# Embedding-interaction kernel: VectorE block transposes and zero-padded copies in place of TensorE transposes and 64-row products

## The chip, the cores and the metric

One core of a Trainium2 chip runs the whole program. The metric is device time in microseconds (us). Engines are named as in the profile: PE is TensorE, PEld its weight load, DVE is VectorE, ACT is ScalarE, POOL is GpSimd, SP is SyncE. The kernel before took 541.88 us as the median of 3 runs (541.75 to 543.47).

## What is computed

For each of 2048 samples, 26 rows of 64 floats are fetched from an embedding table, one for each field, and a 27th row is made from the price. All pairs of the 27 rows are multiplied (351 dot products), a small MLP turns the price row into 64 more numbers, and two more layers give one score. All is float32.

```python
emb = emb_tables[arange(26)[:, None], x_cat]             # 26 x 2048 rows of 64
dense_embed = price[:, None] @ Wp + bp                    # 2048 x 64
feats = concatenate([transpose(emb, (1, 0, 2)), dense_embed[:, None, :]], axis=1)
gram = einsum('bid,bjd->bij', feats, feats)
interactions = gram[:, IU, JU]                            # 351 pairs
h = relu(dense_embed @ W1 + b1)
dense_out = relu(h @ W2 + b2)
t = relu(concatenate([interactions, dense_out], axis=1) @ Wt1 + bt1)
out = (t @ Wt2 + bt2)[:, 0]
```

## The kernel before

The 2048 samples are 16 tiles of 128, one sample to a partition. The program is written by engine, with semaphores; each engine runs its instructions in the order in which they stand.

**POOL** fetches. `gather` (L198 to L202) issues one indirect DMA for one field of one tile: 128 rows of 256 bytes into 64 columns of `gathered`, which has room for two tiles (`BUFFERS = 2`). That makes 26 a tile and 416 in all. Fields go in two chunks (14 and 12). Ahead of each chunk, POOL waits until the same chunk of the tile before has landed and until PE has transposed the chunk whose place it overwrites (L209 to L216):

```python
for c, (f0, f1) in enumerate(CHUNKS):
    if t > 0:
        pool.wait_ge(chunk_gathered[c], 16 * (f1 - f0) * t)
```

**PE** transposes each pair of fields (`transpose_chunk`, 13 a tile) into `ps_trans`. DVE and ACT copy the chunk from there into `feats` (`evacuate_chunk`, L151), which holds one feature column to a partition: 64 partitions for each half of the samples, 32 slots to a sample. ACT writes the price row into slot 0 (`dense_slots`, L239). Then `gram_round` makes the products in two rounds: a matmul takes four samples of one half (64 x 128) as both operands and gives 128 x 128, of which only the four 32 x 32 blocks on the diagonal are wanted. DVE and ACT pick these out of PSUM with copies of 32 x 112 (`evacuate_gram`, L141) into `gram`.

**Batches.** Tiles 0 to 3, 4 to 7, 8 to 11, 12 to 13, 14 and 15 are batches. Once a batch is complete, `top_layer` (L481, L489) and `score` (L497) run on up to 512 columns, between the chunks of the next tile.

**The last tile** is gathered in four chunks of 8, 8, 8 and 2 fields, laid out so that half of its samples are complete after two chunks. Its products go in four rounds, and PE runs matmuls whose result nobody reads (`keep_warm`, L404) between them.

A float32 matmul stands in the profile as two records.

Of the kernel before, what the change touches and what calls it, by code (L numbers as in the profile page):

```python
# [7 lines left out]
BM1, BM2, TM1 = 128, 64, 256  # L8
P = 128
# [9 lines left out]
ROUNDS = 2  # L19
RG = GROUPS // ROUNDS  # L20
SLABS = -(-SLOTS // GROUP)
BANK = 512
CHUNKS = [(0, 14), (14, 26)]
NC = len(CHUNKS)

LAST = TILES - 1
LAST_CHUNKS = [(0, 8), (8, 16), (16, 24), (24, 26)]
LAST_ROUNDS = 4
LAST_RG = GROUPS // LAST_ROUNDS

# [11 lines left out]
WP, BP, B1, B2, BT1, WT2, BT2 = 0, 1, 2, 3, 4, 6, 8  # L42
CONSTS = 9


def rec_kernel(nc, price, x_cat, table, consts, w1, w2, wt1_pairs, wt1_dense, out):
# [3 lines left out]
    with ExitStack() as ctx:  # L50
# [18 lines left out]
        gathered = sb("gathered", [P, BUFFERS * ROW])  # L69
        feats = sb("feats", [P, HALF, PAD])  # L70
# [3 lines left out]
        price_bc = sb("price_bc", [P, BATCH])  # L74
        dense = sb("dense", [D, WIDE * P])
# [8 lines left out]
        def const(col, part=slice(0, P)):  # L84
            return consts_sb[part, col:col + 1]

        ps_gram = pb("ps_gram", [P, 4 * BANK])
        ps_trans = pb("ps_trans", [P, 2 * BANK])
# [8 lines left out]
        price_loaded = sem("price_loaded")  # L97
        pairs_loaded = sem("pairs_loaded")
# [3 lines left out]
        chunk_gathered = [sem(f"chunk_gathered{c}") for c in range(NC)]  # L102
        last_gathered = [sem(f"last_gathered{c}") for c in range(len(LAST_CHUNKS))]
        chunk_transposed = [sem(f"chunk_transposed{c}") for c in range(NC)]
        last_transposed = sem("last_transposed")
# [19 lines left out]
        gram_to = gram[:, :].rearrange("p (w j n h g s) -> p w n h g j s", w=2, j=SLABS, n=WIDE, h=2, g=GROUPS, s=GROUP)  # L125
        gram_from = ps_gram[:, :].rearrange("p (h g s j c) -> p h g s j c", h=2, g=RG, s=GROUP, j=PAD // GROUP, c=GROUP)
        last_from = ps_gram[:, :].rearrange("p (r h g s j c) -> p r h g s j c", r=2, h=2, g=LAST_RG, s=GROUP,
                                            j=PAD // GROUP, c=GROUP)
# [5 lines left out]
        def evacuate_gram(copy, t, r, quads):  # L134

            n = batch_of[t]
            rg = LAST_RG if t == LAST else RG
            source = last_from[:, r % 2] if t == LAST else gram_from
            for s in quads:
                for c in range(GROUP):  # L140
                    last = copy(gram_to[QUAD * c:QUAD * (c + 1), n % 2, t - BATCHES[n][0], :, rg * r:rg * (r + 1), :, s],  # L141
                                source[QUAD * s:QUAD * (s + 1), :, :, s, 0:SLABS, c])
            return last

        def evacuate_chunk(copy, c, q):

            f0, f1 = CHUNKS[c]
            n = (f1 - f0) // 2
            src = ps_trans[:, 0:n * P].rearrange("p (k h b) -> p h b k", k=n, h=2)
            for h in range(2):  # L150
                last = copy(feats[D * h:D * (h + 1), :, 1 + f0 + q:f1 + q:2], src[D * q:D * (q + 1), h, :, :])  # L151
            return last

        def evacuate_unit_chunk(copy, c, kk):

            f0, f1 = LAST_CHUNKS[c]
            src = ps_trans[:, BANK * (c % 2):BANK * (c % 2 + 1)].rearrange("p (m q h b) -> p m q h b", m=BANK // P, q=2, h=2)
# [14 lines left out]
        def _(sp):  # L172
            sp.dma_start(raw_idx[:, 0:FIELDS], x_cat[:, 0:FIELDS]).then_inc(first_idx_loaded, 16)
            sp.dma_start(raw_idx[:, FIELDS:], x_cat[:, FIELDS:]).then_inc(idx_loaded, 16)
            sp.dma_start(price_bc[:, :], price.rearrange("(o b) -> o b", o=1).to_broadcast([P, BATCH])).then_inc(price_loaded, 16)
            sp.dma_start(wt1p_sb[:, :], wt1_pairs).then_inc(pairs_loaded, 16)
# [6 lines left out]
        def _(pool):  # L183
# [36 lines left out]
            pool.wait_ge(chunk_transposed[1], LAST - 1)  # L220
            for c, (f0, f1) in enumerate(LAST_CHUNKS):
                if c == 2:
                    pool.wait_ge(chunk_transposed[0], LAST)
                for f in range(f0, f1):
                    gather(LAST, f, last_gathered[c])

        @block.scalar
        def _(act):
# [6 lines left out]
            act.wait_ge(feats_zeroed, 1)  # L235
# [6 lines left out]
            def odd_fields(c, t):  # L242

                act.wait_ge(chunk_transposed[c], t + 1)
                evacuate_chunk(nc.scalar.copy, c, 1).then_inc(trans_evac_act, 1)

            def odd_last(c):
                act.wait_ge(last_transposed, c + 1)
                evacuate_unit_chunk(nc.scalar.copy, c, 1).then_inc(trans_evac_act, 1)

            def gram_round(r, t):
                act.wait_ge(gram_done, ROUNDS * t + r + 1)
                evacuate_gram(nc.scalar.copy, t, r, (2, 3)).then_inc(gram_evac_act, 1)
# [336 lines left out]
```

## Time and profile before

| | |
|---|---|
| median of the runs | 541.88 us |
| the profiled execution: its own time, its span | 542.26 us, 540.4 us |
| POOL busy | 393.9 us (73%) |
| PE busy, its weight loads | 246.9 us (46%), 179.4 us (33%) |
| ACT busy | 169.8 us (31%) |
| DVE busy | 146.0 us (27%) |
| the 416 gathers | 13,312 packets, 13.66 MB, 30.6% of the DMA engines' span |
| mean granted TensorE clock | 0.706 of full speed |

Busy time counts instructions while they run. The gap between two gathers on POOL is not counted as busy, so 73% does not mean that POOL has 27% to spare. The chain of waits follows the work that ended last back to the start, and its shares say which engine set the end.

### The profile page before, as it was taken

What the parts mean: (1) busy time and instruction counts of PE and PEld (TensorE: products, weight loads), DVE (VectorE), ACT (ScalarE), POOL (GpSimd) and SP (SyncE); (2) the same over time, 40 slices, a digit from 0 to 9 for tenths busy, and PEclk for the clock granted to TensorE, in tenths of its full rate; (3) what the DMA queues carried; (4) which work ended last, traced back from release to release, by engine and by line L of the source; (5) the groups of instructions that cost most, each with busy time, mean ns of one, the idle gap of its engine ahead of it and who ended that gap; (6) DMA issues with size and microseconds to landing.
All of it is one profiled execution on the core that took longest, in us unless ns stands there. A gap on an engine that the chain in (4) does not pass through costs nothing.

```text
span 540.4 us, 4362 instructions
## 1 busy us (share of the span) xinstructions
PE 246.9 (46%) x1496; PEld 179.4 (33%) x1496; DVE 146.0 (27%) x358; ACT 169.8 (31%) x405; POOL 393.9 (73%) x425
## 2 busy tenths in 40 slices
PE   0116133240579515134249823315136960566785
PEld 0104133240534305133244323305134440554664
DVE  3005033040331504133040331403233051332453
ACT  0125123041241603233042351503224052242563
POOL 6777777777777777777777777777777777777750
PEclk9999566555679857555576985755566896678599
DMA  6233332333333333333333333333333332332110
GB/s 187 26 27 27 27 28 27 26 27 26 26 28 26 26 26 28 26 26 28 26 27 27 27 26 26 28 26 27 26 27 27 25 29 26 26 28 27 27 22 2
DMA packets 14360, 16.26 MB, mean 30 GB/s; under 512 B 7169, under 2 KB 7425, under 8 KB 14209
## 3 DMA queue, kind: packets, MB, share of 16 engines
q0 software_dynamic: 13312, 13.66, 30.6%
q1 hardware_dynamic: 578, 2.19, 1.1%
q8 instruction: 12, 0.20, 0.1%
q10 hardware_dynamic: 448, 0.14, 0.1%
q14 instruction: 10, 0.08, 0.1%
HBM read 15.95 MB, written 0.01 MB: 30 GB/s over the span
## 4 chain that ended last, share of the span: by engine, by line
POOL 63%; issue 22%; DMA 6%; PE 6%; ACT 2%; DVE 1%; POOLq 0%
POOL gathered L200 63%; DMA gathered<-in_table,row_idx 6%; PE ps_gram L458 2%; PE ps_mlp L489 2%; ACT gram L141 1%; PE ps_trans L404 1%; DVE gram L141 1%; PE ps_mlp L497 0%; PE ps_mlp L481 0%; PE ps_trans L421 0%; DMA raw_idx<-in_x_cat 0%; ACT feats L166 0%; ACT scores L281 0%; PE ps_mlp L443 0%; PE ps_mlp L448 0%
## 5 line engine op out<-in xcount | busy, mean ns | idle before, releaser
L200 POOL DMA_INDIRECT gathered<-in_table,row_idx x416 | 392.8, 944 | 127.9 <-issue 122.5
L421 PE MATMUL ps_trans<-ident,gathered 128*128 128x128 f32 x208 | 46.1, 386 | 222.7 <-DMA gathered<-in_table,row_idx 222.7
L458 PE MATMUL ps_gram<-feats 64*128 64x128 f32 x1024 | 104.8, 384 | 61.0 <-ACT gram L141 41.1
L141 ACT COPY gram<-ps_gram 32x112 f32<-32x112 f32 (+1 forms) x272 | 97.9, 360 | 107.4 <-PE ps_gram L458 104.6
L141 DVE COPY gram<-ps_gram 32x112 f32<-32x112 f32 (+1 forms) x272 | 97.2, 357 | 116.6 <-PE ps_gram L458 113.3
L458 PEld LDWEIGHTS ps_gram<-feats 64*128 64x128 f32 x1024 | 97.8, 289 | 75.4 <-issue 52.9
L421 PEld LDWEIGHTS ps_trans<-ident,gathered 128*128 128x128 f32 x208 | 35.7, 201 | 233.6 <-issue 233.4
L151 ACT COPY feats<-ps_trans 64x448 f32<-64x448 f32 (+1 forms) x60 | 34.1, 568 | 194.8 <-PE ps_trans L421 194.4
L151 DVE COPY feats<-ps_trans 64x448 f32<-64x448 f32 (+1 forms) x60 | 36.7, 612 | 202.8 <-PE ps_trans L421 202.4
L489 PE MATMUL ps_mlp<-gram,wt1p_sb 128*128 128x512 f32 (+2 forms) x168 | 61.7, 528 | 2.9 <-ACT gram L141 2.9
L489 PEld LDWEIGHTS ps_mlp<-gram,wt1p_sb 128*128 128x128 f32 x168 | 32.7, 228 | 33.9 <-issue 29.5
L370 DVE TENSOR_SCALAR top<-ps_mlp,consts_sb 128x512 f32<-128x512 f32 (+2 forms) x6 | 3.4, 573 | 68.2 <-PE ps_mlp L489 68.2
L239 ACT ACTIVATE feats<-price_bc,consts_sb 64x64 f32<-64x64 f32 x32 | 15.6, 488 | 0.7
L481 PE MATMUL ps_mlp<-dense_out,wt1d_sb 64*128 64x512 f32 (+2 forms) x24 | 14.0, 672 | 1.8 <-ACT dense_out L271 1.8
L276 ACT ACTIVATE top<-ps_mlp,consts_sb 128x512 f32<-128x512 f32 (+2 forms) x6 | 3.3, 545 | 29.3 <-PE ps_mlp L489 29.3
L151 ACT ACT_TABLE_LOAD x1 | 1.3, 1283 | 25.3 <-PE ps_trans L421 25.3
L497 PE MATMUL ps_mlp<-top,consts_sb 128*1 128x512 f32 (+2 forms) x24 | 8.5, 478 | 1.0 <-DVE top L370 1.0
L481 PEld LDWEIGHTS ps_mlp<-dense_out,wt1d_sb 64*128 64x128 f32 x24 | 4.8, 247 | 6.5 <-issue 4.2
L404 PE MATMUL ps_trans<-wt1p_sb,ident 128*128 128x256 f32 x24 | 6.1, 391 | 0.0
L443 PE MATMUL ps_mlp<-dense,w_sb 64*128 64x512 f32 (+2 forms) x12 | 5.4, 533 | 1.5 <-ACT scores L281 1.5
L166 ACT COPY feats<-ps_trans 64x256 f32<-64x256 f32 (+2 forms) x10 | 4.4, 444 | 3.3 <-PE ps_trans L421 3.1
L281 ACT ACTIVATE scores<-ps_mlp,consts_sb 1x512 f32<-1x512 f32 (+2 forms) x6 | 3.2, 535 | 6.5 <-PE ps_mlp L497 6.5
(24 smaller groups left out, 34.9 us busy)
## 6 DMA issues: line engine op xcount, KB each, us to landing
gathered<-in_table,row_idx POOLq DMA_INDIRECT x416, 3.3
price_bc<-in_price SPq DMA_DIRECT2D x1, 1024.0 KB, 5.4
wt1p_sb<-in_wt_pairs SPq DMA_DIRECT2D x1, 896.0 KB, 7.9
raw_idx<-in_x_cat SPq DMA_DIRECT2D x1, 195.0 KB, 2.6
w_sb<-in_w ACTq DMA_DIRECT2D x2, 32.0 KB, 5.1
wt1d_sb<-in_wt_dense ACTq DMA_DIRECT2D x1, 64.0 KB, 7.8
raw_idx<-in_x_cat SPq DMA_DIRECT2D x1, 13.0 KB, 1.7
consts_sb<-in_consts ACTq DMA_DIRECT2D x1, 4.5 KB, 1.9
```

The source lines that it names most:

```text
L141: last = copy(gram_to[QUAD * c:QUAD * (c + 1), n % 2, t - BATCHES[n][0], :, rg * r:rg * (r + 1), :, s], source[QUAD * s:QUAD * (s + 1), :, ...
L151: last = copy(feats[D * h:D * (h + 1), :, 1 + f0 + q:f1 + q:2], src[D * q:D * (q + 1), h, :, :])
L166: last = copy(dst, src[D * kk:D * (kk + 1), m0:m0 + n, :, h, :])
L200: pool.indirect_dma_start(out=gathered[:, to * D:(to + 1) * D], out_offset=None, in_=rows, in_offset=bass.IndirectOffsetOnAxis(ap=row_idx[ ...
L239: return nc.scalar.activation(dst, price_bc[part, first:first + n], ACT.Identity, bias=const(BP, part), scale=const(WP, part))
L404: nc.tensor.matmul(ps_trans[:, BANK * bank:BANK * bank + TM1], ident[:, :], wt1p_sb[:, 0:TM1], start=True, stop=True)
L421: last = nc.tensor.transpose(ps_trans[:, to + k * P:to + (k + 1) * P], gathered[:, base + f * D:base + (f + 2) * D], ident[:, :])
L443: nc.tensor.matmul(ps_mlp[0][:, 0:width(n)], w1_sb[:, :], dense[:, 0:width(n)], start=True, stop=True)\
L458: last = nc.tensor.matmul(ps_gram[:, out_at:out_at + P], group, group, start=True, stop=True)
L481: nc.tensor.matmul(ps_mlp[m][:, 0:w], wt1d_sb[:, m * P:(m + 1) * P], dense_out[:, 0:w], start=True, stop=False)
L489: last = nc.tensor.matmul(ps_mlp[m][:, 0:w], wt1p_sb[:, j * TM1 + m * P:j * TM1 + (m + 1) * P], gram[:, at:at + w], start=False, stop=(j = ...
L497: last = nc.tensor.matmul(ps_mlp[0][0:1, 0:width(n)], const(WT2 + m), top[m][:, 0:width(n)], start=(m == 0), stop=(m == 1))
```

## The change

Tiles 0 to 13 take another path; tiles 14 and 15 both take the path that only tile 15 took before, with its four chunks. For tiles 0 to 13:

- POOL issues the 26 gathers of a tile with one semaphore, `tile_gathered`. Ahead of a tile it waits until that semaphore shows the whole tile before, and until DVE has transposed the tile before that.
- DVE waits for the whole tile and transposes it in one instruction, in blocks of 32 x 32 (`transpose_tile`, L411), from `gathered` into `featq`: partition 32q + e holds column e or 32 + e of the samples 32q to 32q + 31.
- ACT writes the price slot of `featq` ahead of time from `price_q`, a second copy of the prices.
- `pad_quads` (L169) copies `featq` into `padq`, where each group of 32 partitions has its own 128 of 512 columns and the rest stays zero. DVE copies two quarters of the partitions, ACT the other two.
- PE takes 128 partitions of `featq` (16 samples) against 512 columns of `padq`, twice (32 columns of the features each time), accumulating: 16 matmuls a tile in place of 13 transposes and 32 products. Rounds of 3, 3 and 2 groups use two sets of three PSUM banks.
- DVE and ACT pick out the blocks with copies of 32 x 84 and 32 x 56 (L153), 24 a tile each in place of 16, and no longer copy transposes out of PSUM.
- `top_layer` and `score` of a batch run right behind its last tile.

DVE zeroes `featq` and `padq` (128 x 2048 and 128 x 8192) once at the start, and SP issues four more small DMAs.

The core of the diff, engine by engine (POOL, the copies, DVE, PE):

```diff
-            for t in range(LAST):
+            for t in range(TAIL):
                 if t == 0:
                     pool.wait_ge(rows_made, 1)
                 else:
                     pool.wait_ge(rows_made, 3)
-                for c, (f0, f1) in enumerate(CHUNKS):
-                    if t > 0:
-                        pool.wait_ge(chunk_gathered[c], 16 * (f1 - f0) * t)
-
-                    if c == 0 and t > 1:
-                        pool.wait_ge(chunk_transposed[1], t - 1)
-                    if c == 1 and t > 0:
-                        pool.wait_ge(chunk_transposed[0], t)
+                    pool.wait_ge(tile_gathered, 16 * FIELDS * t)
+                if t > 1:
+
+                    pool.wait_ge(tile_transposed, t - 1)
+                for f in range(FIELDS):
+                    gather(t, f, tile_gathered)
+
+            for t in range(TAIL, TILES):
+
+                pool.wait_ge(tile_transposed, t - 1)
+                for c, (f0, f1) in enumerate(TAIL_CHUNKS):
+                    if t > TAIL:
+                        pool.wait_ge(chunk_gathered[c], 16 * (f1 - f0))
                     for f in range(f0, f1):
                         gather(t, f, chunk_gathered[c])
...
+        def pad_quads(copy, quads):
+
+            for q in quads:
+                last = copy(padq[QUAD * q:QUAD * (q + 1), :, :, P * q:P * (q + 1)],
+                            featq[QUAD * q:QUAD * (q + 1), :, :, :].rearrange("p d (g s) j -> p g d (s j)", s=GROUP))
             return last
...
+            def transpose_tile(t):
+
+                dve.wait_ge(tile_gathered, 16 * FIELDS * (t + 1))
+                at = (t % BUFFERS) * ROW
+                nc.vector.transpose(featq[:, :, :, 1:SLOTS].rearrange("p d s f -> p f d s"),
+                                    gathered[:, at:at + ROW].rearrange("p (f d e) -> p f d e", f=FIELDS, d=DHALF))\
+                    .then_inc(tile_transposed, 1)
+
+            def pad(t):
+                dve.wait_ge(tile_transposed, t + 1)
+                dve.wait_ge(slots_set, DHALF * (t + 1))
+                pad_quads(nc.vector.tensor_copy, (0, 1)).then_inc(padded_dve, 1)
...
+            for t in range(TAIL):
                 n = batch_of[t]
-                even_fields(0, t)
-                if t == BATCHES[n][0] and n > 0:
+                transpose_tile(t)
+                pad(t)
+                for r in range(NR):
+                    main_round(t, r)
+                if t + 1 == BATCHES[n][1]:
+                    top_relu(n)
...
+            def main_round(t, r):
+                if r == 0:
+                    pe.wait_ge(padded_dve, t + 1)
+                    pe.wait_ge(padded_act, t + 1)
+
+                wait_gram_evac(max(NR * t + r - 1, 0))
+                g0, g1 = ROUNDS[r]
+                for g in range(g0, g1):
+                    to = BANK * (bank_of(t, r) + g - g0)
+                    for d in range(DHALF):
+                        last = nc.tensor.matmul(ps_main[:, to:to + BANK], featq[:, d, GROUP * g:GROUP * (g + 1), :],
+                                                padq[:, g, d, :], start=(d == 0), stop=(d == DHALF - 1))
+                last.then_inc(gram_done, 1)
```

How the instructions stand on POOL, from the first gather on, with the semaphores that each waits for. Before:

```order
L200 DMA gathered<-in_table,row_idx 128x64 [waits rows_made]
L200 DMA gathered<-in_table,row_idx 128x64 x25
L200 DMA gathered<-in_table,row_idx 128x64 [waits chunk_gathered0,rows_made]
L200 DMA gathered<-in_table,row_idx 128x64 x13
L200 DMA gathered<-in_table,row_idx 128x64 [waits chunk_transposed0,chunk_gathered1]
L200 DMA gathered<-in_table,row_idx 128x64 x11
```

And now:

```order
L224 DMA gathered<-in_table,row_idx 128x64 [waits rows_made]
L224 DMA gathered<-in_table,row_idx 128x64 x25
L224 DMA gathered<-in_table,row_idx 128x64 [waits tile_gathered,rows_made]
L224 DMA gathered<-in_table,row_idx 128x64 x25
L224 DMA gathered<-in_table,row_idx 128x64 [waits tile_transposed,tile_gathered,rows_made]
L224 DMA gathered<-in_table,row_idx 128x64 x25
```

The first gather of a tile waited for the first chunk of the tile before, which lies twelve gathers back; it now waits for the gather right ahead of it. Thirteen gathers carry this wait, the first of tiles 1 to 13.

DVE, one tile. Before, two copies for each chunk and sixteen for the products:

```order
L151 COPY feats<-ps_trans 64x64x7 [waits chunk_transposed0]
L151 COPY feats<-ps_trans 64x64x7
L151 COPY feats<-ps_trans 64x64x6 [waits chunk_transposed1]
L151 COPY feats<-ps_trans 64x64x6
L141 COPY gram<-ps_gram 32x2x8x7 [waits gram_done]
L141 COPY gram<-ps_gram 32x2x8x7 x7
```

And now:

```order
L411 STREAM_TRANSPOSE featq<-gathered 128x26x64 [waits tile_gathered]
L169 COPY padq<-featq 32x16x128 [waits slots_set,tile_transposed]
L169 COPY padq<-featq 32x16x128
L153 COPY gram<-ps_main 32x4x3x7 [waits gram_done]
L153 COPY gram<-ps_main 32x4x3x7 x7
L153 COPY gram<-ps_main 32x4x3x7 [waits gram_done]
L153 COPY gram<-ps_main 32x4x3x7 x7
L153 COPY gram<-ps_main 32x4x2x7 [waits gram_done]
L153 COPY gram<-ps_main 32x4x2x7 x7
```

DVE now reads `gathered` itself, and its two copies into `padq` go from SBUF to SBUF, where all its copies before came out of PSUM. The transpose of a tile stands behind every copy of the tile before it.

## Rows read from the trace of the kernel before

**Rows 1.** The page's chain that ended last: shares of the span by engine.

```profile
POOL 63%; issue 22%; DMA 6%; PE 6%; ACT 2%; DVE 1%; POOLq 0%
```

**Rows 2.** What POOL waited for: us in total, times, longest.

```profile
POOL gathered L200 <- issue: 122.5, 402, 0.3
POOL gathered L200 <- DMA gathered<-in_table,row_idx: 4.0, 13, 0.3
```

**Rows 3.** Groups of one shape: count | busy us, mean ns | idle before.

```profile
L200 POOL DMA_INDIRECT gathered<-in_table,row_idx x416 | 392.8, 944 | 127.9 <-issue 122.5 <-DMA gathered<-in_table,row_idx 4.0 <-DVE row_idx L341 1.5
...
L141 DVE COPY gram<-ps_gram 32x112 f32<-32x112 f32 x240 | 88.8, 370 | 111.8 <-PE ps_gram L458 109.0
...
L239 ACT ACTIVATE dense<-price_bc,consts_sb 64x512 f32<-64x512 f32 x3 | 2.4, 812 | 0.1
...
L239 ACT ACTIVATE dense<-price_bc,consts_sb 64x128 f32<-64x128 f32 x2 | 1.0, 494 | 0.1
...
L141 DVE COPY gram<-ps_gram 32x56 f32<-32x56 f32 x32 | 8.4, 263 | 4.8 <-PE ps_gram L458 4.3
```

**Rows 4.** Timeline of the start, DVE and POOL: start us, us, instruction.

```profile
2.92 0.18 DVE L335 TENSOR_SCALAR clamped<-wrapped 128x26 f32<-128x26 f32 x1
...
3.61 1.11 POOL L200 DMA_INDIRECT gathered<-in_table,row_idx  x1 [1.46 <-DVE row_idx L341]
3.84 0.36 DVE L333 TENSOR_SCALAR wrap<-raw_idx 128x390 f32<-128x390 int32 x1 [0.52 <-DMA raw_idx<-in_x_cat]
4.24 0.57 DVE L334 TENSOR_TENSOR wrapped<-wrap,raw_idx 128x390 f32<-128x390 f32 x1
4.84 0.36 DVE L335 TENSOR_SCALAR clamped<-wrapped 128x390 f32<-128x390 f32 x1
5.02 1.00 POOL L200 DMA_INDIRECT gathered<-in_table,row_idx  x1 [0.30 <-issue]
...
6.25 1.76 DVE L352 MEMSET feats<- 128x2048 f32 x1 [0.38 <-issue]
6.33 0.94 POOL L200 DMA_INDIRECT gathered<-in_table,row_idx  x1 [0.30 <-issue]
```

**Rows 5.** Timeline around the last gather of tile 0.

```profile
35.05 0.94 POOL L200 DMA_INDIRECT gathered<-in_table,row_idx  x1 [0.30 <-issue]
36.30 0.94 POOL L200 DMA_INDIRECT gathered<-in_table,row_idx  x1 [0.30 <-issue]
...
38.61 1.14 PEld L421 LDWEIGHTS ps_trans<-ident,gathered 128*128 128x128 f32 x6 [13.77 <-issue]
```

**Rows 6.** The chain in order of time, at tile 14's last gather: start, us.

```profile
489.43 3.37 DMA gathered<-in_table,row_idx
```

**Rows 7.** Timeline of POOL at the end: its last instruction.

```profile
521.89 0.94 POOL L200 DMA_INDIRECT gathered<-in_table,row_idx  x1 [0.30 <-issue]
```

**Rows 8.** Stretches of one tile: length, PE, PEld, DVE, ACT, POOL busy, PEclk, DMA share, GB/s.

```profile
263.00:295.00 32.00, 20.58 (x92) 13.41 (x93) 8.45 (x20) 10.01 (x23) 24.08 (x27) 0.64 0.34 26
295.00:328.00 33.00, 17.66 (x104) 8.94 (x102) 9.11 (x21) 12.00 (x26) 25.08 (x27) 0.88 0.33 27
```

**Rows 9.** Timeline of PE in one batch's top layer and the products behind it.

```profile
157.00 7.49 PE L489 MATMUL ps_mlp<-gram,wt1p_sb 128*128 128x512 f32 x14
...
165.47 6.28 PE L489 MATMUL ps_mlp<-gram,wt1p_sb 128*128 128x512 f32 x14
...
174.40 2.06 PE L458 MATMUL ps_gram<-feats 64*128 64x128 f32 x32
```

**Rows 10.** Timeline of the last two tiles: a top layer of 256 columns, tile 15's copies.

```profile
480.75 4.75 PE L489 MATMUL ps_mlp<-gram,wt1p_sb 128*128 128x256 f32 x14
...
486.06 3.29 PE L489 MATMUL ps_mlp<-gram,wt1p_sb 128*128 128x256 f32 x14
...
520.86 4.46 ACT L141 COPY gram<-ps_gram 32x56 f32<-32x56 f32 x16 [0.74 <-PE ps_gram L458]
...
525.40 1.24 ACT L166 COPY feats<-ps_trans 64x256 f32<-64x256 f32 x2
```

More of the change, by code:

```diff
@@ L101, in rec_kernel @@
         feats_zeroed = sem("feats_zeroed")
[L102 to L105, printed above, removed]
+        tile_gathered = sem("tile_gathered")
+        tile_transposed = sem("tile_transposed")
+        slots_set = sem("slots_set")
+        padded_dve = sem("padded_dve")
+        padded_act = sem("padded_act")
+        chunk_gathered = [sem(f"chunk_gathered{c}") for c in range(NTC)]
+        chunk_transposed = sem("chunk_transposed")
         trans_evac_dve = sem("trans_evac_dve")
@@ L132, in width, with bank_of, evacuate_round @@
             return (BATCHES[n][1] - BATCHES[n][0]) * P
-        def evacuate_gram(copy, t, r, quads):
+        def bank_of(t, r):
+            return 3 * ((NR * t + r) % 2)
+        def evacuate_round(copy, t, r, parts):
+            n, (g0, g1), b = batch_of[t], ROUNDS[r], bank_of(t, r)
+            for s in parts:
+                for c in range(GROUP):
+                    last = copy(gram_q[QUAD * c:QUAD * (c + 1), n % 2, t - BATCHES[n][0], :, g0:g1, :, s],
+                                main_from[QUAD * s:QUAD * (s + 1), :, b:b + g1 - g0, s, 0:SLABS, c])
+            return last
@@ L136, in evacuate_gram, with evacuate_tail_round @@
+        def evacuate_tail_round(copy, t, r, parts):
             n = batch_of[t]
-            rg = LAST_RG if t == LAST else RG
-            source = last_from[:, r % 2] if t == LAST else gram_from
-            for s in quads:
+            for s in parts:
                 for c in range(GROUP):
-                    last = copy(gram_to[QUAD * c:QUAD * (c + 1), n % 2, t - BATCHES[n][0], :, rg * r:rg * (r + 1), :, s],
-                                source[QUAD * s:QUAD * (s + 1), :, :, s, 0:SLABS, c])
@@ L143, in evacuate_gram @@
-            return last
[L145 to L151, printed above, removed]
+                    last = copy(gram_h[QUAD * c:QUAD * (c + 1), n % 2, 0, :, TAIL_RG * r:TAIL_RG * (r + 1), :, s],
+                                tail_from[QUAD * s:QUAD * (s + 1), r % 2, :, :, s, 0:SLABS, c])
@@ L454, in gram_matmuls, with tail_round @@
+            def tail_round(t, r):
+                k, e = NR * TAIL + TAIL_ROUNDS * (t - TAIL) + r, NTC * (t - TAIL)
+                if r == TAIL_ROUNDS // 2 and t == TILES - 1:
+                    wait_trans_evac(e + NTC - 1)
+                    keep_warm(TO_GRAM, 0)
+                wait_trans_evac(e + (2 if r < TAIL_ROUNDS // 2 else NTC))
+                pe.wait_ge(dense_slot_set, 2 * (t - TAIL + 1))
+                wait_gram_evac(k - 1)
+                for g in range(TAIL_RG):
                     for h in range(2):
-                        at = (first + g) * GROUP
+                        at = (TAIL_RG * r + g) * GROUP
@@ L477, in top_layer @@
+                        last = nc.tensor.matmul(ps_main[:, to:to + P], group, group, start=True, stop=True)
+                last.then_inc(gram_done, 1)
             def top_layer(n):
@@ L560 @@
         consts[half:half + D, BP] = x["L0_rec_bp"]
+    for q in range(QUADS):
+        for d in range(DHALF):
+            consts[QUAD * q:QUAD * (q + 1), WPQ + d] = x["L0_rec_Wp"][0, QUAD * d:QUAD * (d + 1)]
+            consts[QUAD * q:QUAD * (q + 1), BPQ + d] = x["L0_rec_bp"][QUAD * d:QUAD * (d + 1)]
     consts[:BM1, B1] = x["L0_rec_b1"]
@@ L569 @@
     idx = cat.transpose(2, 1, 0).copy()
-    idx[:, -1] = cat[:, -1].reshape(FIELDS // 2, 2, 2, UNITS, UNIT).transpose(1, 2, 4, 3, 0).reshape(P, FIELDS)
+    for t in range(TAIL, TILES):
+        idx[:, t] = cat[:, t].reshape(FIELDS // 2, 2, 2, UNITS, UNIT).transpose(1, 2, 4, 3, 0).reshape(P, FIELDS)
     idx = idx.reshape(P, TILES * FIELDS)
```

285 lines of the change are left out of this document (141 added, 144 removed).

## The prediction

> **What bounds the kernel now.** I read the chain that ended last first, then what POOL waited for, then POOL's timeline at both ends. The chain puts 63% of the span on POOL and 22% on "issue" [rows 1]; its largest line is the gather. POOL waits for nothing but its own issue: 402 gaps of at most 0.3 us, and 13 waits put down to a DMA that are no longer than those gaps [rows 2]. So the gathers run at one pace: the first starts at 3.61 [rows 4], the 416th at 521.89 [rows 7], and 518.28 / 415 = 1.249 us, which is 0.94 of work and 0.30 of gap. A tile is 26 x 1.249 = 32.5 us. Behind the start of the last gather 542.26 - 521.89 = 20.4 us remain. PE is busy for 18 to 21 us of a tile, ACT for 10 to 12, DVE for 8.5 to 9 [rows 8]. All of the work that the change makes cheaper hides behind the gathers; only what touches POOL's pace, or the last 20 us, can move the time.
>
> **What the change takes away: nothing on the path.** It takes 13 transposes and 32 products a tile from PE and the copies of transposes from DVE and ACT. Their cover is POOL's 32.5 us a tile, so I cost them at 0. If the cover were gone, a tile of the new path would set the pace; I work that out below.
>
> **The new wait of POOL.** Before, POOL's wait at a tile's start was for a chunk twelve gathers back. Now the first gather of tiles 1 to 13 waits until the gather right ahead of it has landed. A last gather takes 3.37 us from its start to its landing [rows 6]. As a check from the side of PE: the last gather of tile 0 starts at 35.05 and PE wakes for it at 38.61, 3.56 us on [rows 5]. POOL then needs what it needs behind any releaser, 0.30. The next gather so starts 3.67 us behind the last one in place of 1.25: 2.42 us lost, thirteen times, 31.5 us. Bounds: 2.12 if the wake hides in the landing (27.6 in all), and 2.6 (33.8). This term has no slack to disappear in, since POOL has none. Behind POOL are queued all later gathers, and everything else waits for these.
>
> **The copies into padq.** DVE has two a tile, 28 in all, of 2048 elements from SBUF to SBUF. None stands in the trace. The nearest rows are the one-operand operations at the start: 26 elements take 0.18 us and 390 take 0.36, 0.49 ns an element, where the two-operand one takes 0.57 [rows 4]. By that a copy takes 0.18 + 2022 x 0.00049 = 1.18 us. What matters is whether POOL can work meanwhile. Two such fast operations overlap the first two gathers, by 0.36 and 0.18 us, and these gathers take 1.11 and 1.00 us where all others take 0.94: 0.23 us lost for 0.54 us of overlap, 0.43 [rows 4]. The memset of 1.76 us beside the next gather costs it nothing (0.94). The ends: 0, if the first gathers are long for being first, and the whole of the copies, 28 x 1.18 = 33 us. I take the ratio of the rows, 0.43 x 33 = 14.2 us.
>
> The Trainium skill speaks against the change here (SBUF — State Buffer, "SBUF: two separate sides"): while DVE runs a float32 copy from SBUF to SBUF in its two-port mode, GpSimd is locked out of the port pair that they share and cannot write the descriptors of its DMAs. By that rule the term would be near the whole 33 us and the sum 609; it is a rival below. The rows agree in sign, and their 0.43 is less than a full lock.
>
> **DVE, ACT and PE in a main tile.** From the landing: the transpose, 1664 elements at the 1.04 ns an element of the two-operand row, 1.9 us (unknown; were it twice that, the rest still fits). ACT's two copies into padq: its slope is (812 - 494) / 384 = 0.83 ns an element [rows 3], so 0.49 + 1920 x 0.00083 = 2.1 us each, 4.2; DVE's lie beside them. PE: 16 matmuls of 512 columns are 32 records of 6.28 / 14 = 0.449 us [rows 9], 14.4 us, and 2.5 more for a slow start as in the first half of the top layer. The copies of 32 x 84 take about 0.32 us (between 0.263 and 0.370 [rows 3]), eight a round, beside the next round's matmuls; the last round's eight add 2.1. Together 25 us, under the 32.5 + 2.4 + 1.0 of POOL. Behind a batch's last tile comes the top layer, 2 x 6.28 + 2.1, and DVE is free at about 41 us, six late for the next tile. POOL asks for that transpose only when a further tile has landed, some 29 us later. No stall, cost 0.
>
> **The end.** Tile 14 now comes behind a late tile 13. Counted on the clock of the profile before, tile 13 lands at 460.4, its products are out at 486, its top layer of 256 columns (4.75 + 3.29 and 1.4 [rows 10]) and score end at about 496. Tile 14 then has all its rows; its copies, two small layers and four rounds (4.46 us of copies for two rounds [rows 10]) take some 18 us, to 514. Tile 15's early part (top layer of tile 14, score, two chunks, two rounds) takes 13 us, to 527.4, where it ended at 520.86 + 4.46 = 525.3. The copies of the third chunk, which started at 525.40 [rows 10], start 2 us later. So +2 us, between 0 (a warmer clock) and 6.
>
> **Start.** The memsets of 128 x 2048 and 128 x 8192 end near 17 us by the row of 1.76 us, the four small DMAs too; the first tile lands at 38. Cost 0, covered by the first 26 gathers.
>
> **Sum,** against the profiled execution's own 542.26 (span 540.4; it lies 0.4 above the median, which changes nothing): 542.3 + 31.5 + 14.2 + 2.0 = 590.0 us.
>
> **Rivals.**
> (A) The forecast: POOL's waits and a part of the copies' time, 582 to 600 us. Chance 0.40.
> (B) The copies hold POOL for nearly their whole length: 542.3 + 31.5 + 33 + 2 = 609, from 600 to 611. For it: the two long gathers, and copies longer than a gather leave it no way around. Against it: gather and fast operation overlapped by 0.54 us and lost only 0.23. Chance 0.30.
> (C) The copies cost POOL nothing, and the first two gathers were long only for being first: 542.3 + 31.5 + 2 = 576, from 570 to 582. The memset speaks for it. Chance 0.20.
> (D) The main tile's chain on DVE, ACT and PE becomes the bound. DVE transposes a tile only when it has copied out all products of the one before, so the steps above are in series. If PE stays at 1.2 GHz, its 32 records take 28.8 us, a tile 37, and a batch of four with its top layer about 4 x 37 + 31 = 179 us against POOL's 4 x 35.9 = 144: 35 us a batch, 3.5 batches, about 700 us. It decides from 36 us a tile on average, top layer included (25 + 15 / 4 = 29 by my sum). Against it: granted clock 0.88 in the tile with the batch's work, 0.64 ahead of it [rows 8], and 0.449 us a record late in a burst [rows 9]; the new bursts are longer than the old. Anything over 612 us is here. Chance 0.06.
> (E) Not slower. The mechanism: the pace of 1.249 us is set behind POOL, by DMA queues that drain no faster, so that each pause is made up by quicker gathers and only the last 20 us count. It would have to make up 2.42 us over 26 gathers, a pace of 1.156 or less. Then the time is 542 (540 to 544). Against it: the first three gathers, into empty queues, start 1.41 and 1.31 us apart, not closer than the rest [rows 4], and the DMA engines are busy for a third of the time [rows 8]. Chance 0.04. That the change doesn't do what it says has no room of its own: whatever PE does, the thirteen waits stand in the order of POOL.
>
> **How the numbers follow.** The time is A's, 590. The range takes in the bounds of the landing and of the copies: from 571 (27.6 and no port cost) to 611 (33 for the copies). It leaves out D, E and the outermost of the others. About 0.3%, 1.6 us, is what a measurement of this kernel can tell from no change. Slower by more than that are A to D, 0.96; E is shared out, 0.02 within it and 0.02 faster.
>
> **What the profile of the changed kernel would show.** Thirteen waits of POOL for the DMA of about 2.7 us each, 0.3 of which is the usual gap. The gathers that start beside DVE's copies longer than 0.94 us, two or three a tile, by 1.0 us in sum; none longer in B's absence would mean C, 2.2 us or more in sum means B. DVE's copies at 1.2 us, unless they wait themselves for POOL, and its transpose at 1.9. Thirteen stretches of 36 us from tile to tile in place of 32.5. PE busy for 14 to 17 us of each. About 22 us from the last gather's start to the end. The prediction is wrong if the stretch of a tile is not 26 steady gathers and a pause: if it ends with a wait for DVE's transpose, D is at work.

## The result and the profile after

The changed kernel takes 615.53 us as the median of 9 runs (614.97 to 619.47), the kernel before 542.91 in 10 runs of the same sessions. The ratio is 1.136, with a 95% interval of 1.133 to 1.139: slower by 73 us. The forecast was 590, from 571 to 611. The profiled execution took 615.18 us.

The page and POOL's waits in the kernel after, which answer to [rows 1 to 3]. Ahead of the fences: busy time, share of the span, instructions; then who was waited for, us in total, times, longest; then groups of one shape with count, busy us, mean ns and idle time before.

```profile
PE 329.8 (54%) x866; PEld 150.2 (24%) x866; DVE 215.5 (35%) x480; ACT 206.7 (34%) x511; POOL 414.6 (68%) x425
```

```profile
POOL gathered L224 <- issue: 168.6, 402, 4.3
POOL gathered L224 <- DMA gathered<-in_table,row_idx: 7.0, 13, 3.3
```

```profile
L224 POOL DMA_INDIRECT gathered<-in_table,row_idx x416 | 413.4, 994 | 177.1 <-issue 168.6 <-DMA gathered<-in_table,row_idx 7.0 <-DVE row_idx L376 1.5
L510 PE MATMUL ps_main<-padq,featq 128*128 128x512 f32 x448 | 228.8, 672 | 258.3 <-issue 212.6 <-ACT padq L169 45.7
...
L169 ACT COPY padq<-featq 32x2048 f32<-32x2048 f32 x28 | 53.0, 1893 | 146.2 <-DVE featq L411 145.9
L411 DVE STREAM_TRANSPOSE featq<-gathered 128x1664 f32<-128x1664 f32 x14 | 41.8, 2989 | 125.4 <-DMA gathered<-in_table,row_idx 125.4
...
L169 DVE COPY padq<-featq 32x2048 f32<-32x2048 f32 x28 | 34.1, 1216 | 1.1 <-ACT featq L279 0.4
```

POOL works 413.4 us in its gathers in place of 392.8 and idles 177.1 in place of 127.9 [rows 3]. These are 20.6 and 49.2 us, and together they are nearly the whole loss. Most of POOL's pauses at a tile's start are put down to "issue" here; only their place in the order says that they are waits for a landing. Every engine but POOL is busy for about half of the span at most, but none was relieved: PE works 329.8 us in place of 246.9, DVE 215.5 in place of 146.0 and ACT 206.7 in place of 169.8.

POOL's timeline around the first tile's end shows the two effects that were forecast, beside DVE and ACT (start us, us, instruction, idle before); it answers to [rows 5]:

```profile
35.10 0.94 POOL L224 DMA_INDIRECT gathered<-in_table,row_idx  x1 [0.30 <-issue]
38.72 2.98 DVE L411 STREAM_TRANSPOSE featq<-gathered 128x1664 f32<-128x1664 f32 x1 [20.14 <-DMA gathered<-in_table,row_idx]
39.36 0.95 POOL L224 DMA_INDIRECT gathered<-in_table,row_idx  x1 [3.31 <-DMA gathered<-in_table,row_idx]
40.61 0.95 POOL L224 DMA_INDIRECT gathered<-in_table,row_idx  x1 [0.30 <-issue]
41.73 3.80 ACT L169 COPY padq<-featq 32x2048 f32<-32x2048 f32 x2 [20.28 <-DVE featq L411]
41.73 2.44 DVE L169 COPY padq<-featq 32x2048 f32<-32x2048 f32 x2
41.86 2.44 POOL L224 DMA_INDIRECT gathered<-in_table,row_idx  x1 [0.30 <-issue]
44.61 0.95 POOL L224 DMA_INDIRECT gathered<-in_table,row_idx  x1 [0.30 <-issue]
```

The wait: 39.36 - 35.10 = 4.26 us from gather to gather in place of 1.25. The copies: a gather that starts 0.13 us behind the start of the first ends 0.13 us behind the end of the second, 2.44 us long. The two gathers beside the transpose, at 39.36 and 40.61, keep their 0.95.

The wait at a later tile's start, the third, with DVE's wake and POOL's:

```profile
108.94 0.94 POOL L224 DMA_INDIRECT gathered<-in_table,row_idx  x1 [0.30 <-issue]
112.31 2.98 DVE L411 STREAM_TRANSPOSE featq<-gathered 128x1664 f32<-128x1664 f32 x1 [12.18 <-DMA gathered<-in_table,row_idx]
113.03 0.94 POOL L224 DMA_INDIRECT gathered<-in_table,row_idx  x1 [3.15 <-issue]
```

DVE starts 3.37 us behind the last gather's start and POOL 0.72 later. Tile 12 left out, where DVE is still busy, DVE starts 3.28 to 3.64 us behind (median 3.37), and POOL 0.72 to 0.74 behind DVE in all but the first tile, where it is 0.64.

A third effect was not forecast. In the middle of tile 4, with no wait in POOL's order:

```profile
161.29 0.95 POOL L224 DMA_INDIRECT gathered<-in_table,row_idx  x1 [0.30 <-issue]
163.66 2.51 ACT L153 COPY gram<-ps_main 32x84 f32<-32x84 f32 x8 [7.70 <-PE ps_main L510]
163.66 2.51 DVE L153 COPY gram<-ps_main 32x84 f32<-32x84 f32 x8 [9.05 <-PE ps_main L510]
166.33 0.95 POOL L224 DMA_INDIRECT gathered<-in_table,row_idx  x1 [4.10 <-issue]
```

The 113th gather stands at 161.29, the 226th at 323.69, the 339th at 488.71, and behind each POOL pauses for 5.0 to 5.2 us from start to start.

The end, which answers to [rows 7, 10]:

```profile
591.70 0.94 POOL L224 DMA_INDIRECT gathered<-in_table,row_idx  x1 [0.30 <-issue]
...
593.77 4.30 ACT L162 COPY gram<-ps_main 32x56 f32<-32x56 f32 x16 [0.74 <-PE ps_main L528]
...
598.31 1.96 ACT L185 COPY feats<-ps_main 64x256 f32<-64x256 f32 x4 [0.24 <-PE ps_main L484]
```

The last gather starts at 591.70, 23.5 us before the execution's end, where 20.4 were left before. The third chunk's copies start 6.6 us behind it in place of 3.5.

I added up the distances between the starts of all 416 gathers, each less the usual 1.249 us, for this trace and for each experiment's. This table is read from POOL's timeline in that way ("stretched" are the gathers over 1.05 us, the first two left out, each less 0.945):

| us | before | after |
|---|---|---|
| 13 waits at a tile's start | 0 | 37.4 (2.88 each) |
| stretched gathers | 0 | 19.9 (16 gathers) |
| single pauses | 0 | 11.7 (3) |
| the pace of all others, and the start | 0 | 0.9 |
| behind the last gather | 20.4 | 23.5, 3.1 more |

Unrounded their sum is 72.9 us, and 542.26 + 72.9 = 615.2.

### The profile page after: what moved, and what is told of

It is laid out like the page before. It is cut to its first block and busy times, and to the rows that moved or that the text cites. A ratio compares the mean times of both kernels' runs of the same rounds, so it can differ in the third digit from the quotient of the medians.

```text
span 613.3 us, 3324 instructions
## 1 busy us (share of the span) xinstructions
PE 329.8 (54%) x866; PEld 150.2 (24%) x866; DVE 215.5 (35%) x480; ACT 206.7 (34%) x511; POOL 414.6 (68%) x425
## 5 line engine op out<-in xcount | busy, mean ns | idle before, releaser
L224 POOL DMA_INDIRECT gathered<-in_table,row_idx x416 | 413.4, 994 | 177.1 <-issue 168.6
L510 PE MATMUL ps_main<-padq,featq 128*128 128x512 f32 x448 | 228.8, 672 | 258.3 <-issue 212.6
L510 PEld LDWEIGHTS ps_main<-padq,featq 128*128 128x128 f32 x448 | 95.0, 217 | 390.4 <-issue 390.4
L153 DVE COPY gram<-ps_main 32x84 f32<-32x84 f32 (+1 forms) x336 | 97.9, 291 | 189.9 <-PE ps_main L510 185.9
L153 ACT COPY gram<-ps_main 32x84 f32<-32x84 f32 (+1 forms) x336 | 98.5, 293 | 164.8 <-PE ps_main L510 161.4
L169 ACT COPY padq<-featq 32x2048 f32<-32x2048 f32 x28 | 53.0, 1893 | 146.2 <-DVE featq L411 145.9
L411 DVE STREAM_TRANSPOSE featq<-gathered 128x1664 f32<-128x1664 f32 x14 | 41.8, 2989 | 125.4 <-DMA gathered<-in_table,row_idx 125.4
L169 DVE COPY padq<-featq 32x2048 f32<-32x2048 f32 x28 | 34.1, 1216 | 1.1 <-ACT featq L279 0.4
L162 DVE COPY gram<-ps_main 32x56 f32<-32x56 f32 x64 | 16.4, 257 | 11.9 <-PE ps_main L528 11.0
L162 ACT COPY gram<-ps_main 32x56 f32<-32x56 f32 x64 | 16.6, 259 | 6.5 <-PE ps_main L528 5.8
L528 PE MATMUL ps_main<-feats 64*128 64x128 f32 x128 | 11.6, 350 | 3.2 <-DVE feats L185 3.2
```

The source lines that it names most:

```text
L153: last = copy(gram_q[QUAD * c:QUAD * (c + 1), n % 2, t - BATCHES[n][0], :, g0:g1, :, s], main_from[QUAD * s:QUAD * (s + 1), :, b:b + g1 - ...
L162: last = copy(gram_h[QUAD * c:QUAD * (c + 1), n % 2, 0, :, TAIL_RG * r:TAIL_RG * (r + 1), :, s], tail_from[QUAD * s:QUAD * (s + 1), r % 2, ...
L169: last = copy(padq[QUAD * q:QUAD * (q + 1), :, :, P * q:P * (q + 1)], featq[QUAD * q:QUAD * (q + 1), :, :, :].rearrange("p d (g s) j -> p ...
L224: pool.indirect_dma_start(out=gathered[:, to * D:(to + 1) * D], out_offset=None, in_=rows, in_offset=bass.IndirectOffsetOnAxis(ap=row_idx[ ...
L411: nc.vector.transpose(featq[:, :, :, 1:SLOTS].rearrange("p d s f -> p f d s"), gathered[:, at:at + ROW].rearrange("p (f d e) -> p f d e", ...
L510: last = nc.tensor.matmul(ps_main[:, to:to + BANK], featq[:, d, GROUP * g:GROUP * (g + 1), :], padq[:, g, d, :], start=(d == 0), stop=(d = ...
```

## The experiments

Theory 1 is that table: POOL loses all of it, by three separate causes. The rival is that the new chain on DVE, ACT and PE sets the pace. Every edit is against the changed kernel unless it says otherwise. Kernel times are medians; the kernel before took 540.99 to 542.19 beside them.

**No wait for the tile before.**

```diff
-                    pool.wait_ge(tile_gathered, 16 * FIELDS * t)
...
+                    pool.wait_ge(tile_gathered[t % 2], 16 * FIELDS * (t // 2))
...
-                    gather(t, f, tile_gathered)
+                    gather(t, f, tile_gathered[t % 2])
```

> The changed kernel with one semaphore for even and one for odd tiles in place of tile_gathered, so that POOL's wait at a tile's start is for gathers that landed 26 gathers ago. Nothing else is changed. Theory 1 (the time went to 13 waits of 2.88 us, to one gather a tile that is stretched by 1.4 us beside DVE's copies into padq, and to three single pauses of POOL of 3.9 us): the 13 waits go, 615.2 - 37.4 = 578 us, the stretched gathers stay. If the three single pauses come from the same kind of wait they go too, and it is 566. Rival (the chain on DVE, ACT and PE sets the pace of a tile): the time stays above 605, and POOL waits for DVE's transpose in place of the landing.

Measured: 564.53 us, 1.041 of before (1.037 to 1.046). All 13 waits and all three single pauses are gone; the stretched gathers are still there, 17.5 us. The rival falls: POOL never waits for the transpose. The wait kept the gathers of two tiles apart in the one semaphore's count. Two semaphores in turn do that without it, so a wait that the kernel can do without cost 37 us, and something that went with it 11.7 more.

**The wait alone, in the kernel before.** It asks for `chunk_gathered[1]` of the tile before as well, at the start of tiles 1 to 13.

```diff
+                    if c == 0 and t > 0 and t < LAST - 1:
+                        pool.wait_ge(chunk_gathered[1], 16 * (CHUNKS[1][1] - CHUNKS[1][0]) * t)
```

> The kernel before, with one more wait at the start of tiles 1 to 13: POOL waits there until the second chunk of the tile before has landed, the gather right ahead. Theory 1: 13 waits of 2.9 us, 542.3 + 37.4 = 580 us. If the single pauses belong to waits for a landing in general, they appear here as well, and it is 591. Rival (a pause is made up by quicker gathers behind it): 545 or less.

Measured: 579.35 us, 1.068 of before (1.064 to 1.072). POOL's timeline at the end of the first tile:

```profile
35.11 0.95 POOL L200 DMA_INDIRECT gathered<-in_table,row_idx  x1 [0.30 <-issue]
39.30 0.94 POOL L200 DMA_INDIRECT gathered<-in_table,row_idx  x1 [3.23 <-DMA gathered<-in_table,row_idx]
```

The 13 waits sum to 38.1 us, and no single pause appears. The price of the wait is settled from both sides, and the single pauses don't belong to it.

**ACT makes all copies into padq.** DVE's `pad_quads` call and PE's wait for it are left out, and ACT's is

```diff
-                pad_quads(nc.scalar.copy, (2, 3)).then_inc(padded_act, 1)
+                pad_quads(nc.scalar.copy, (0, 1, 2, 3)).then_inc(padded_act, 1)
```

> The changed kernel with all four copies into padq on ACT and none on DVE. Theory 1: no gather is longer than 0.95 us behind the first, and the 20 us of stretched gathers go: 615.2 - 20 = 595 us; ACT's two more copies (3.8 us a tile) hide in POOL's 37 us a tile. Rival (the stretch beside the copies is DVE's transpose, or SBUF being busy, whoever copies): gathers stay stretched, now beside ACT's copies for up to 7.6 us, and the time is 615 or more.

Measured: 601.09 us. The gathers beside ACT's copies:

```profile
41.88 7.62 ACT L169 COPY padq<-featq 32x2048 f32<-32x2048 f32 x4 [20.39 <-DVE featq L411]
42.01 0.95 POOL L224 DMA_INDIRECT gathered<-in_table,row_idx  x1 [0.30 <-issue]
43.26 0.94 POOL L224 DMA_INDIRECT gathered<-in_table,row_idx  x1 [0.30 <-issue]
```

No gather is stretched, so the stretch is DVE's doing. The last gather starts at 570.83, 20.9 us earlier, but 31.0 us follow it in place of 23.5: tile 13's transpose starts 5.8 us behind that tile's last gather in place of 3.3, its copies take 3.8 us longer on ACT, and all that stands behind them is later. The gain measured, 14.4 us, is less than the 20 expected for that reason.

**DVE copies the upper partitions,** and ACT the lower ones.

```diff
-                pad_quads(nc.vector.tensor_copy, (0, 1)).then_inc(padded_dve, 1)
+                pad_quads(nc.vector.tensor_copy, (2, 3)).then_inc(padded_dve, 1)
```

> The changed kernel with DVE copying the partitions 64 to 127 into padq and ACT 0 to 63, the other way round than in the change. If DVE's fast copies hold a path to SBUF as a whole (theory 1), nothing changes: one gather a tile is 2.4 us long, and the time is 615. If they hold only the partitions that they touch, and POOL's work lies in the lower ones, the stretch goes and the time is 595.

Measured: 618.95 us, within the changed kernel's own runs, and 615.34 in the profiled execution; 16 stretched gathers, 19.7 us. Which partitions DVE copies makes no difference.

**The same wait, two semaphores.** The semaphores alternate as in the first experiment, and POOL still waits for the whole tile before.

```diff
-                    pool.wait_ge(tile_gathered, 16 * FIELDS * t)
+                    pool.wait_ge(tile_gathered[(t - 1) % 2], 16 * FIELDS * ((t - 1) // 2 + 1))
```

> The changed kernel with one semaphore for even and one for odd tiles, as in no_tile_wait, but with POOL's wait for the whole tile before kept. The single pauses of POOL stood behind the 113th, 226th and 339th gather, and were gone in no_tile_wait, which took away both the wait and the one long run of gathers on one semaphore. Theory 1 (they belong to the one semaphore): the 13 waits and the stretched gathers stay, the three pauses go, 615.2 - 11.7 = 603.5 us. Rival (they belong to the waits for a landing together with the copies): they stay, 615 us.

Measured: 605.99 us (602.42 to 610.21). Waits 37.5, stretched 19.4, no single pause, and the last gather starts at 579.86, 11.8 us earlier. The pauses belong to the one semaphore. It is not the total on a semaphore that brings them: each of the two counted 182 gathers here, and none came. The profiled execution is the longest of the four, with 30.4 us behind the last gather.

**One semaphore for seven tiles, then another.**

```diff
-                    gather(t, f, tile_gathered)
+                    gather(t, f, tile_gathered[t // 7])
```

The waits of POOL and DVE ask for the same tiles as before, on the semaphore that counts them.

> The changed kernel with its wait kept, one semaphore for tiles 0 to 6 and another for tiles 7 to 13. If a pause comes behind every 113 gathers that follow each other on one semaphore, there is one behind gather 113, one behind 182 + 113 = 295 (no 226 and no 339), and the time is 615.2 - 3.9 = 611 us. If it comes with the count of all gathers, the three stay where they were, 615 us.

Measured once: 617.22 us. POOL's timeline at the only two pauses, the first behind gather 113, the second behind gather 295:

```profile
160.99 0.94 POOL L224 DMA_INDIRECT gathered<-in_table,row_idx  x1 [0.30 <-issue]
166.02 0.95 POOL L224 DMA_INDIRECT gathered<-in_table,row_idx  x1 [4.09 <-issue]
```

```profile
422.22 0.94 POOL L224 DMA_INDIRECT gathered<-in_table,row_idx  x1 [0.30 <-issue]
427.34 0.94 POOL L224 DMA_INDIRECT gathered<-in_table,row_idx  x1 [4.17 <-issue]
```

The places are the ones that the first reading gave, 113 and 182 + 113; the last gather starts at 586.74, 5.0 us earlier. The time missed its 611 all the same: 30.5 us follow the last gather. A part of why stands in the stretches from there to the span's end (length, busy us of PE, PEld, DVE, ACT, POOL, granted clock, DMA share, GB/s), first of this run, then of the changed kernel:

```profile
586.70:615.20 28.50, 21.05 (x138) 17.35 (x137) 11.88 (x41) 13.46 (x45) 0.94 (x1) 0.81 0.02 3
```

```profile
591.70:613.30 21.60, 15.62 (x132) 12.80 (x131) 10.31 (x37) 11.52 (x40) 0.94 (x1) 1.00 0.02 4
```

PE's work in the end was granted 0.81 of the full clock here, 1.00 there. The last top layer's two bursts of 14 records take 3.33 and 2.78 us here, 1.80 and 1.83 there. The other part is a later tile 14: the third chunk's copies start 10.7 us behind the last gather in place of 6.6. Why the clock differed stays open. That the same makes the difference of 4 us between the changed kernel's own runs (615 and 619) is likely and not shown.

**Two-operand copies.** The first experiment's kernel, with DVE's copies made as max(x, x).

```diff
-                pad_quads(nc.vector.tensor_copy, (0, 1)).then_inc(padded_dve, 1)
+                pad_quads(lambda o, i: nc.vector.tensor_tensor(o, i, i, ALU.max), (0, 1)).then_inc(padded_dve, 1)
```

> no_tile_wait, with DVE's two copies into padq made as the maximum of featq with itself, a two-operand operation. By the row of 1.04 ns an element each takes 2.3 us in place of 1.2. Theory 1 (what holds POOL is the fast form of the one-operand copy, not DVE reading and writing SBUF): no gather is stretched, the 17.5 us of stretched gathers go and the last gather starts at about 522; DVE is later by 2.2 us a tile, which hides. With the 25 us that no_tile_wait takes behind its last gather: 547 us. Rival (any such work of DVE on SBUF holds POOL, for as long as it lasts): the stretched gathers get longer, 575 us or more.

Measured: 578.84 us, 14 slower than with copies. My theory falls: the two-operand form holds POOL too, 28 gathers, 32.2 us. The time is the rival's, though no gather is held for as long as the operations last, 4.57 us. How it does is in the two timelines, first of no_tile_wait with copies, then of this kernel:

```profile
41.36 1.63 POOL L224 DMA_INDIRECT gathered<-in_table,row_idx  x1 [0.30 <-issue]
...
41.65 2.44 DVE L169 COPY padq<-featq 32x2048 f32<-32x2048 f32 x2
43.30 1.62 POOL L224 DMA_INDIRECT gathered<-in_table,row_idx  x1 [0.30 <-issue]
```

```profile
41.72 4.57 DVE L418 TENSOR_TENSOR padq<-featq 32x2048 f32<-32x2048 f32 x2
42.69 2.14 POOL L224 DMA_INDIRECT gathered<-in_table,row_idx  x1 [0.30 <-issue]
45.13 1.99 POOL L224 DMA_INDIRECT gathered<-in_table,row_idx  x1 [0.30 <-issue]
```

With copies, the first copy ends at 42.87 and the second at 44.09. The gather that had begun ahead of them ends 0.12 us behind the first; the one that begins inside the second ends at 44.92, 0.83 behind it. The two-operand operations end at 44.00 and 46.29. The gathers that begin inside them end at 44.83 and 47.12, again 0.83 behind each, and the first of them is not held a second time although the second operation runs by then. All of it fits one reading: a gather does something in its first 0.12 us that waits for either form of DVE's operation to end, then has 0.83 us to go, and the last 0.12 of these wait for a copy but not for the two-operand form. This was read from the ends, not tried by itself, but the traces bear it out. From the third gather on, 190 gathers of the eight traces that have such operations overlap one, and 185 of them end within 0.05 us of where this reading puts them. In the other five the copy began 0.57 to 0.64 us into the gather: the gather kept its 0.94 us, and it was the copy that took 1.35 to 1.41 us in place of 1.22. It seems that POOL can hold DVE too. One of them, in no_tile_wait (the two copies together, 2.63 us in place of 2.44):

```profile
182.57 0.94 POOL L224 DMA_INDIRECT gathered<-in_table,row_idx  x1 [0.30 <-issue]
183.16 2.63 DVE L169 COPY padq<-featq 32x2048 f32<-32x2048 f32 x2 [0.43 <-ACT featq L279]
```

**The copies alone, in the kernel before.** For tiles 0 to 13, ahead of the products' copies:

```diff
+                if t < LAST - 1:
+                    for q in range(2):
+                        last = nc.vector.tensor_copy(spare_out[QUAD * q:QUAD * (q + 1), :].rearrange("p (a b) -> p a b", a=16),
+                                                     spare_in[QUAD * q:QUAD * (q + 1), :].rearrange("p (a b) -> p a b", a=16))
+                    last.then_inc(spare_copied, 1)
```

> The kernel before, with two copies on DVE of 32 x 2048 from SBUF to SBUF added to each of tiles 0 to 13, between two tensors that nothing else uses. Theory 1 (the copies alone hold POOL, whatever else the kernel does): two gathers a tile of about 1.5 us each, or one of 2.4, as in no_tile_wait, 542.3 + 14 x 1.3 = 560 us. Rival (the stretch in the changed kernel comes from the transpose or the products): no gather is stretched, 542 us.

Measured: 559.94 us, 1.032 of before (1.028 to 1.037). DVE and POOL in tile 2:

```profile
75.14 1.42 POOL L203 DMA_INDIRECT gathered<-in_table,row_idx  x1 [0.30 <-issue]
75.21 2.45 DVE L386 COPY spare_out<-spare_in 32x2048 f32<-32x2048 f32 x2
76.86 1.62 POOL L203 DMA_INDIRECT gathered<-in_table,row_idx  x1 [0.30 <-issue]
78.78 0.94 POOL L203 DMA_INDIRECT gathered<-in_table,row_idx  x1 [0.30 <-issue]
```

26 stretched gathers, 17.3 us. Two copies a tile, on an engine that was idle for three quarters of the kernel before, cost 18 us of time.

**Both parts undone.** Two semaphores without the wait, and ACT makes all copies into padq.

> Both parts undone at once: the two semaphores of no_tile_wait (no wait for the tile before, no single pauses) and ACT making all four copies into padq. Theory 1 (every microsecond that the change cost before the last gather went to POOL's waits, single pauses and stretched gathers): no gap but 0.30 us and no gather over 0.95 us behind the first two, the last gather starts at 3.75 + 415 x 1.250 = 522.5, and with 25 to 31 us behind it, as in no_tile_wait and act_pads_all, 548 to 554 us. Rival (the new path on DVE, ACT and PE is a bound of its own, hidden so far by POOL's delays, now that ACT has 3.8 us more a tile): POOL waits for DVE's transpose, and the last gather starts after 530.

Measured: 568.46 us, a miss. POOL does as expected: one pace throughout, the last gather at 522.33. But 45.1 us follow it. The chain of the main tiles, now with four copies in a row on ACT, is slower than POOL. From tile 3's transpose to tile 7's, a batch with its top layer, it takes 133.4 us, and from there to tile 11's 133.2; POOL gathers four tiles in 129.8. Tile 13's transpose starts 19.5 us behind that tile's last gather in place of 3.3. PE's row for tile 13, and ACT's for tile 15's third chunk:

```profile
487.59 16.04 PE L507 MATMUL ps_main<-padq,featq 128*128 128x512 f32 x32 [12.96 <-ACT padq L169]
```

```profile
550.52 1.23 ACT L185 COPY feats<-ps_main 64x256 f32<-64x256 f32 x2 [0.34 <-PE ps_main L482]
```

Tile 13's products are made from 487.6 to 503.6, though its last row was asked for at 457; tile 15's third chunk is copied at 550.5, 28 us behind the last gather in place of 3.5. With POOL freed, the new path is the bound. The rival was right in that, though it does not show as a wait of POOL, which is two tiles ahead. So none of these kernels beats the one before.

**All three causes, in the kernel before.** before_plus_copies, with one semaphore for tiles 0 to 13 and the wait for it; PE waits for whole tiles.

```diff
-                    if t > 0:
-                        pool.wait_ge(chunk_gathered[c], 16 * (f1 - f0) * t)
+                    if c == 0 and t > 0 and t < LAST - 1:
+                        pool.wait_ge(tile_gathered, 16 * FIELDS * t)
-                        gather(t, f, chunk_gathered[c])
+                        gather(t, f, tile_gathered if t < LAST - 1 else next_to_last_gathered)
```

> The kernel before, with its own transposes, products and copies, and the three things that hold POOL in the changed kernel added: one semaphore for all gathers of tiles 0 to 13 with a wait for the whole tile ahead of each of tiles 1 to 13, and the two copies of before_plus_copies a tile. PE's transposes of a first chunk now wait for the whole tile, which hides. Theory 1: 13 waits (37.4), three single pauses at gathers 113, 226 and 339 (11.7) and the stretched gathers (17 to 20) add up, 542.3 + 66 to 69 = 609 to 611 us, so that the whole of the changed kernel's loss but its longer end is made without a single one of its new instructions of PE. Rival (the single pauses need the new path): no pauses, 598 us.

Measured: 619.49 us. Waits 37.5, stretched 19.0, three single pauses of 11.6 us behind gathers 113, 226 and 339: 68.1 us before the last gather starts, at 590.05, where the changed kernel has 69.8. The old transposes and products, with the three causes added, lose as much on POOL as the new ones do. What is over the forecast lies behind the last gather: 33.2 us in the profiled execution (623.29 us, the longest of the five) in place of 20.4. PE takes tile 14 only as a whole and starts on it 29.0 us ahead of the last gather in place of 44.0, so the expectation's "which hides" failed here. The last top layer's bursts also take 3.33 and 2.62 us in place of 1.80 and 1.83. The two were not separated.

## Why the prediction was wrong

The sign, the bound and the two main mechanisms held; the time lay 4.5 us above the range. Against the profiled execution the sum is 25.2 us short: 11.7 for single pauses, 5.9 for the waits, 5.7 for the copies, 1.1 for the end and 0.9 for the rest.

- **What the change takes away: 0.** Right as a cost, but not as told: the new path made no engine's work less (PE is busy for 83 us more, DVE for 70, ACT for 37). That extra time hides behind the gathers, but for what the copies do to POOL.
- **The new wait, 31.5 us.** Measured 37.4. The mechanism and the count of 13 were right. Mis-sized was POOL's wake. The landing of 3.37 us was right: DVE starts on a landed tile 3.37 us behind the last gather's start (median). POOL starts 0.72 behind DVE, where I gave it 0.30, the gap that it has behind its own work. That is 0.42 in each wait, 5.5 of the 5.9 us. My upper bound, 2.6 a wait, was too low for the 2.88 measured.
- **The copies into padq, 14.2 us.** Measured 19.9, between the ends. A copy takes 1.22 us (forecast 1.18). The ratio of 0.43 came out of [rows 4] by dividing a loss by an overlap, and that was the wrong sum. The second gather there ends at 6.02, which is 0.82 us behind the end of DVE's operation at 5.20, just as the caught gathers of the experiments do: the row showed the whole lock, but a gather caught so shortly loses only 0.06 us. The first gather's 0.17 us were not DVE's at all: it takes 1.11 to 1.12 us in eleven of the twelve traces, though DVE's operation begins anywhere from 0.03 us ahead of it to 0.53 behind (in the twelfth, 0.05 ahead, it is caught and takes 1.29). What counts is when DVE ends, not how long the two overlap. Nor do two or three gathers a tile get longer, as I had it, but 16 in 14 tiles.
- **The lock.** Of the Trainium skill's rule (SBUF — State Buffer, "SBUF: two separate sides") the trace agrees with the lock: a gather whose last 0.12 us meet a copy ends 0.12 to 0.13 us behind it. It does not agree with the 33 us that I drew from the rule: a gather that is past its start goes on beside a copy until near its end, so that 19.9 of 34.1 us are lost. The same page of the Trainium skill has two-operand operations leave descriptor generation alone, there as an inference ("Who interferes with whom"). The run with max(x, x) says otherwise for these gathers, with 32.2 us lost of 63.8. That section of the Trainium skill also has such operations hold GpSimd's reads of SBUF, and a gather reads its indices there; whether that read is what waits was not tried.
- **"These gathers run at one pace."** This is the step that failed outright: I took the gathers of the new kernel to be steady but for the 13 waits, and had no term for the 11.7 us of single pauses that POOL makes when all gathers count on one semaphore. Without them the time would have been 603.5, in the range. Nothing in the trace of the kernel before could show them, since it never puts more than 14 gathers in a row on one semaphore. What in the chip makes the pause stays open.
- **The end, +2 us.** Measured +3.1, by the forecast's own chain: the third chunk's copies start 3.1 us later behind the last gather.
- **DVE, ACT and PE in a main tile: 25 us, no stall.** No stall, right. The transpose took 2.99 us, not 1.9, ACT's copies 1.89, not 2.1. My sum for when DVE is free behind a batch adds up to 39.7 us, not 41, which changes nothing. What I passed over is how little lead the chain keeps: with four copies on ACT it takes 33.3 us a tile, top layer included, against POOL's 32.5. Less ACT's 3.8 that is an estimate of 29.5 for the chain of the change, near the 29 of my sum.
- **Rivals.** The time lies nearer to B (0.30) than to A, but that is luck: B's 33 us for the copies are 13 too many, A's 14.2 are 5.7 too few, and the pauses and the longer waits, which neither had, fill the gap. C fell by the stretched gathers, D by the first experiment, E by the second.

## What to carry to other kernels

When one engine's issue is the bound, count what a change puts into that engine's order, and what other engines do to it; a wait for the DMA right ahead costs a round trip each time, 2.9 us here. Two semaphores in turn keep the counts of two tiles apart without it. Fast SBUF-to-SBUF work on VectorE isn't free beside indirect DMAs of GpSimd, however idle VectorE is, and taking it off must not lengthen the chain that sets the end.

## What the runs showed of the hardware

- POOL pauses for 3.8 to 4.0 us more than its usual pace behind each 113 gathers that follow one another on one semaphore. With one semaphore the pauses stood behind gathers 113, 226 and 339 in four kernels, and behind 113 and 295 where the semaphore changed after 182. With a change every 12, 14 or 26 gathers there was none in any of the seven kernels that have it. What POOL counts is open.
- Two fast copies of DVE, 2.44 us together, cost POOL 1.1 to 1.6 us, by where they fall (1.24 to 1.42 on average by kernel), whichever half of the partitions they touch. Two-operand operations of the same size, 4.57 us together, cost it 2.0 to 3.1 (2.3 on average). ACT's copies of the same data and DVE's transpose and memsets cost it nothing.
- The landing of a gather wakes DVE 3.3 to 3.6 us behind the gather's start in the changed kernel's trace, and POOL 0.64 to 0.74 us later still.
- A copy of DVE that begins 0.57 to 0.64 us into a gather is the one that waits: 1.35 to 1.41 us in place of 1.22, in five cases.
